# Grouped attention inside a chain of four conditional residual layers: one weighing round for four heads, sums added up before their product, reciprocal by logarithm and exponential

## The diff under test

- `probs` holds a whole group (four key blocks of four heads). One weighing round (`weigh`) multiplies four heads of a key block by their values, in place of two heads with values and ones. GpSimd adds the four blocks of exponentials up (three additions of 128x2048), and one round with ones takes the sums of a group; in the last group of a batch only two blocks are added, and three rounds are taken (`sums`).
- The reciprocal is taken on ScalarE in the sums' bank as Exp(-Ln(x)), in place of VectorE's.
- The scores with the own position are taken with the queries on the partitions (16 columns). Maxima, own weights (high and low part) and a one are gathered in 13 columns for each query block, transposed by TensorE, copied by VectorE from `pv` into the stacked queries of the first head and from there to the other three heads. A matmul with a constant (`spread_self`) spreads the own weight over the partitions, another (`begin_sums`) starts the sums with it.
- Sums, reciprocal and normalisation of a group lie in the next group's tiles; chunks are put into the loop over exponentials (`beside_next`).
- The low parts of queries and keys share one buffer, and the stacks are filled by way of DRAM (six writes of 256 KB, then one read of each whole stack). `wo_s` shares `ts_s`, so Wo's two parts are kept in DRAM and read again for each batch (2 MB). The transformation of the next batch is held in `x2_s`, and VectorE makes both its parts.
- The scale is put into q, and one table set for Ln and Exp is named at the start.

```diff
-        probs = sb("probs", [P, 2, 2, D])
+        probs = sb("probs", [P, C, HG, D])
...
+            def keep(which, s, src, places, ready, count, kept):
+                sp.wait_ge(ready, count)
+                for t in places:
+                    sp.dma_start(qk_rows[s, which, :, t], src[:, :].bitcast(F32)).then_inc(kept, 16)
...
+                    sp.wait_ge(sp_ready, freed)
+                sp.wait_ge(hi_kept, hi_count)
+                sp.wait_ge(lo_kept, lo_count)
+                sp.dma_start(kst[0:ROW_MASK, s].bitcast(F32),
+                             qk_rows[s, 1].rearrange("h t d n -> (t d) h n")).then_inc(kst_in[s], 16)
+                sp.dma_start(qst[0:ROW_MASK, s].bitcast(F32),
+                             qk_rows[s, 0].rearrange("h t d n -> (t d) h n")).then_inc(qst_in[s], 16)
...
+                def prob_tile(g, t):
...
+                        pe.wait_ge(rows_in, HG * group + h0 + 2)
+                        pe.wait_ge(red_ready, TILES * group + TILES + t - 1)
                     else:
-                        pe.wait_ge(red_ready, TILES * group + t - 1)
-                    score_tile(t, lambda j: qst[0:K_MAX, slot, h0 + j, cols(c)],
-                               lambda j: kst[0:K_MAX, slot, h0 + j, :])
+                        pe.wait_ge(probs_ready, TILES * group + t - 1)
+                    for j in range(2):
+                        mm = pe.matmul(sc[t % 2][:, j], kst[0:K_ALL, slot, h0 + j, cols(c)], qst[0:K_ALL, slot, h0 + j, :],
+                                       start=True, stop=True)
+                    mm.then_inc(sp_ready, 1)
+
+                def self_scores(g):
+
+                    group = G * i + g
+                    pe.wait_ge(prod_ready, group + 1)
+                    wait(pe, num_ready, group)
+                    for c in range(C):
+                        mm = pe.matmul(pv[:, HG * c:HG * c + HG], q_f[:, cols(c)], blocks, start=True, stop=True)
+                    mm.then_inc(ss_ready, 1)
+
+                def transpose_rows(g):
+
+                    group = G * i + g
+                    pe.wait_ge(ones_set, 1)
+                    pe.wait_ge(elo_ready, group + 1)
+                    pe.wait_ge(nself_ready, group + 1)
+                    for c in range(C):
+                        mm = pe.transpose(pv[0:ROWS, cols(c)], rows[:, c, :], ident)
+                    mm.then_inc(rowsT_ready, 1)
+
+                def spread_self(g):
+
+                    group = G * i + g
+                    pe.wait_ge(selw_ready, 1)
+                    pe.wait_ge(rows_in, HG * group + 1)
+                    wait(pe, norm_ready, group)
+                    pe.matmul(ms[:, :], selw_r[0:K_SELF, :], qst[0:K_SELF, g % 2, 0, :], start=True, stop=True
+                              ).then_inc(wb_ready, 1)
+
+                def weigh(g, c):
+
+                    group = G * i + g
+                    if c == 0 and g == 0:
+                        pe.wait_ge(v_ready, C * (i + 1))
+                    pe.wait_ge(probs_ready, TILES * group + 2 * c + 2)
+                    for h in range(HG):
+                        row = DH * h
+                        mm = pe.matmul(pv[row:row + DH, :], v_sb[:, c, P * g + row:P * g + row + DH],
+                                       probs[:, c, h], start=(c == 0), stop=(c == C - 1),
+                                       tile_position=(0, row))
+                    mm.then_inc(probs_used, 1)
+
...
+                def add_up(g, c, last_part):
+
+                    for h in range(HG):
+                        row = DH * h
+                        mm = pe.matmul(ms[row:row + DH, :], ones, probs[:, c, h], start=False, stop=last_part,
+                                       tile_position=(0, row))
+                    if last_part:
+                        mm.then_inc(dn_ready, 1)
+
+                def begin_sums(g):
+
+                    pe.wait_ge(u_ready, G * i + g + 1)
+                    pe.matmul(ms[:, :], selw_r[ROW_MASK:K_SELF, :], qst[ROW_MASK:K_SELF, g % 2, 0, :], start=True,
+                              stop=False, tile_position=(ROW_MASK, 0))
+
+                def sums(g):
+
+                    if g < G - 1:
+                        pe.wait_ge(all_ready, (G - 1) * i + g + 1)
+                        add_up(g, 0, True)
+                    else:
+                        add_up(g, 2, False)
+                        add_up(g, 3, False)
+                        pe.wait_ge(pair_ready, G * i + g + 1)
+                        add_up(g, 0, True)
...
-                    for t in range(2):
-                        pe.wait_ge(red_ready, TILES * group + TILES - 1 + t)
-                        prob_scores(t)
-                    for n in range(14, 16):
-                        beside(n)
-                    for t in range(TILES):
-                        c, h0 = t // 2, 2 * (t % 2)
-                        if t == TILES - 1:
-
-                            if g < G - 1:
-                                max_tile(g + 1, 0)
-                            else:
-                                l2_out(i, last, 0, 0)
-                        pe.wait_ge(probs_ready, TILES * group + t + 1)
-
-                        for j in range(2):
-                            row = DH * (h0 + j)
-                            pe.matmul(pv[row:row + DH, :], v_sb[:, c, P * g + row:P * g + row + DH], probs[:, t % 2, j],
-                                      start=(c == 0), stop=(c == C - 1), tile_position=(0, row))
-                        for j in range(2):
-                            row = (DH * (h0 + j) + P // 2) % P
-                            mm = pe.matmul(dn[row:row + DH, :], ones, probs[:, t % 2, j], start=(c == 0),
-                                           stop=(c == C - 1), tile_position=(0, row))
-                        mm.then_inc(probs_used, 1)
-                        if t + 2 < TILES:
-                            prob_scores(t + 2)
-
+                    max_tile(g, 0)
+                    beside_next(1)
+                    self_scores(g)
+                    if g:
+                        begin_sums(g - 1)
+                    max_tile(g, 1)
+                    beside_next(2)
+                    max_tile(g, 2)
+                    beside_next(1)
+                    max_tile(g, 3)
+                    beside_next(2)
+                    max_tile(g, 4)
+                    beside_next(1)
+                    max_tile(g, 5)
+                    beside_next(1)
+                    max_tile(g, 6)
+                    beside_next(2 if g == 2 else 1)
+                    max_tile(g, 7)
+                    beside_next(5 if g == 2 else 4)
+                    transpose_rows(g)
+                    prob_tile(g, 0)
+                    prob_tile(g, 1)
+                    beside_next(2)
+                    if g:
+                        sums(g - 1)
+                    prob_tile(g, 2)
+                    prob_tile(g, 3)
+                    weigh(g, 0)
+                    prob_tile(g, 4)
+                    prob_tile(g, 5)
+                    weigh(g, 1)
+                    prob_tile(g, 6)
+                    spread_self(g)
+                    prob_tile(g, 7)
+                    weigh(g, 2)
+                    beside_next(3 if g == 2 else 1)
+                    weigh(g, 3)
+
+                for m in range(2):
+                    for kc in range(C - 1):
+                        l2_out(i, last, m, kc)
...
+            def reciprocal(i, g):
+
+                group = G * i + g
+                act.wait_ge(dn_ready, group + 1)
+                act.activation(ms[:, :], ms[:, :], ACT.Ln).then_inc(ln_ready, 1)
+                act.wait_ge(ln_ready, group + 1)
+                act.activation(ms[:, :], ms[:, :], ACT.Exp, scale=-1.0).then_inc(recip_ready, 1)
+
...
+                    self_weight(i, g)
+                    if g < G - 1:
+                        self_values(i, g)
                     for t in range(TILES):
...
-
-                            hi(ts_s[:, 0, t - 3], raw_l0(i + 1, t - 3), t_hi)
-                    if g == G - 2 and not last:
-                        hi(wblk[:, 0, 0], raw_l0(i + 1, C), xb_hi)
-                take_results(i, G - 1)
+                        prob_tile(i, g, t)
+                        if g and t == 1:
+                            reciprocal(i, g - 1)
...
+            def add_probs(c, other, ready):
+                pool.tensor_tensor(probs[:, c], probs[:, c], probs[:, other], ALU.add).then_inc(ready, 1)
...
+                    pool.wait_ge(probs_used, C * group + 2)
+                    add_probs(0, 1, pair_ready)
                     if g < G - 1:
...
-                        x_lo_block(i + 1, 0)
-                add_self(i, G - 1)
...
+                        pool.wait_ge(rest_ready, (G - 1) * i + g + 1)
+                        pool.wait_ge(pair_ready, group + 1)
+                        add_probs(0, 2, all_ready)
...
+            def spread_rows(i, g):
+
+                group, s = G * i + g, g % 2
```

(144 more changed lines are left out.)

538 lines of the change are left out of this document (256 added, 282 removed).

## The computation

```python
x = x + einsum('bij,bjk->bik', T[steps - 1], x)                 # layer 0
x = x + einsum('bnh,boh->bno', x, weight[subject]) + bias[subject]   # layer 1
# layer 2: seq1 = x, seq2 = a second input
query = seq2 + b_self
key = concatenate([seq1 + b_prev, seq2 + b_self], 1)
value = concatenate([seq1, seq2], 1)
q, k, v = heads(query @ Wq + bq), heads(key @ Wk + bk), heads(value @ Wv + bv)
score_prev = einsum('bhqd,bhkd->bhqk', q, k[:, :, :l1]) * SCALE
score_self = (q * k[:, :, l1:]).sum(-1, keepdims=True) * SCALE
score_prev = where(mask, score_prev, -inf)                      # by the batch's length
weights = softmax(concatenate([score_prev, score_self], -1))
attn = einsum('bhqk,bhkd->bhqd', weights[..., :-1], v[:, :, :l1])
attn = attn + weights[..., -1:] * v[:, :, l1:]
x = x + attn @ Wo + bo
x = x + einsum('bti,bio->bto', x, W[cat]) + b[cat]              # layer 3
```

## Baseline

| what | value |
|---|---|
| time, median of 3 runs | 1493.45 us (1492.88 to 1493.97) |
| the profiled execution's own time, its span | 1493.22 us, 1491.4 us |
| PE busy (share of the span) | 1421.1 us (95%) |
| DVE busy | 841.3 us (56%) |
| ACT busy | 576.3 us (39%) |
| POOL busy | 379.9 us (25%) |
| granted TensorE clock | 0.995 |
| moved by DMA | 115.26 MB, 77 GB/s |

### One profiled run, no edit

The page is one execution under the profiler, slowest core; times in us unless marked ns, Lnnn a source line. Parts: engine busy times, 40 slices in busy tenths (PEclk is TensorE's granted clock), DMA queues, the critical chain, the costliest instruction groups (busy, mean ns, idle before and its releaser), DMA issues.

```text
span 1491.4 us, 19196 instructions
## 1 busy us (share of the span) xinstructions
PE 1421.1 (95%) x6752; PEld 883.0 (59%) x6752; DVE 841.3 (56%) x889; ACT 576.3 (39%) x790; POOL 379.9 (25%) x288
## 2 busy tenths in 40 slices
PE   6899999999999998999989999899999999999988
PEld 5655467554675456745666455665556555575635
DVE  5456754457644576346763477535774367644653
ACT  4334532355324542245322453234442344423433
POOL 5112331222412234022341132412323123231212
PEclk9999999999999999999999999999999999999989
DMA  6412333223232222322223132331323313231220
GB/s 208 122 47 63 88 96 86 53 64 92 86 93 54 70 70 86 102 56 78 65 83 103 44 80 63 93 93 43 85 57 99 88 43 86 69 100 45 51 64 29
DMA packets 75542, 115.26 MB, mean 77 GB/s; under 512 B 19759, under 2 KB 19887, under 8 KB 75464
## 3 DMA queue, kind: packets, MB, share of 16 engines
q1 hardware_dynamic: 75208, 113.82, 27.8%
q10 hardware_dynamic: 256, 0.26, 0.1%
HBM read 55.02 MB, written 8.41 MB: 43 GB/s over the span
## 4 chain that ended last, share of the span: by engine, by line
PE 74%; DVE 15%; issue 4%; ACT 4%; SPq 1%; POOL 1%; DMA 1%; DVEq 0%; ACTq 0%
PE pv L566 17%; PE sc L464 16%; PE gb L358 13%; PE gb L360 12%; PE gb L359 12%; DVE mx L930 4%; PE dn L513 2%; DVE x_s L821 2%; DVE den L890 2%; DVE xres L866 2%; DVE xres L863 1%; ACT num L627 1%; ACT den L626 1%; PE pv L534 1%; SPq L242 1%
## 5 line engine op out<-in xcount | busy, mean ns | idle before, releaser
L930 DVE TENSOR_REDUCE mx<-sc 128x2 f32<-128x1024 f32 x256 | 301.6, 1223 | 346.6 <-PE sc L464 346.5
L692 ACT ACTIVATE probs<-sc 128x1024 f32<-128x1024 f32 x256 | 258.7, 1024 | 279.2 <-PE sc L464 272.2
L566 PE MATMUL pv<-probs,v_sb 128*32 128x512 f32 x1024 | 270.0, 606 | 0.3 <-ACT probs L692 0.3
L570 PE MATMUL dn<-probs,cst 128*32 128x512 f32 x1024 | 270.2, 606 | 0.0
L464 PE MATMUL sc<-kst,qst 97*128 97x512 f32 x512 | 179.7, 435 | 5.0 <-DVE mx L930 5.0
L464 PEld LDWEIGHTS sc<-qst,kst 98*128 98x128 f32 x512 | 81.5, 189 | 170.2 <-issue 161.6
L464 PE MATMUL sc<-qst,kst 98*128 98x512 f32 x512 | 176.9, 437 | 2.6 <-DMA qst<-negm 2.6
L739 POOL TENSOR_TENSOR wblk<-raw,wblk 128x512 fp32r<-128x512 f32 x92 | 123.7, 1348 | 192.2 <-ACT wblk L598 191.6
L464 PEld LDWEIGHTS sc<-kst,qst 97*128 97x128 f32 x512 | 92.2, 190 | 81.0 <-issue 55.6
L750 POOL TENSOR_TENSOR q_lo<-q_f,q_hi 128x512 fp32r<-128x512 f32 x32 | 42.0, 1312 | 274.1 <-ACT q_hi L602 274.1
L890 DVE RECIPROCAL den<-den 128x512 f32<-128x512 f32 x32 | 107.1, 3346 | 0.3
(11 more groups left out here) (135 smaller groups left out, 2727.0 us busy)
## 6 DMA issues: line engine op xcount, KB each, us to landing
raw<-in_w_blk SPq DMA_DIRECT2D x64, 256.0 KB, 2.8
qst<-q_hi SPq DMA_DIRECT2D x256, 64.0 KB
kst<-k_hi SPq DMA_DIRECT2D x256, 64.0 KB
raw<-in_Tt SPq DMA_DIRECT2D x32, 256.0 KB, 3.1
raw<-in_seqT SPq DMA_DIRECT2D x32, 256.0 KB, 2.7
qst<-q_lo SPq DMA_DIRECT2D x128, 64.0 KB
kst<-k_lo SPq DMA_DIRECT2D x128, 64.0 KB
out_t<-xres SPq DMA_DIRECT2D x32, 256.0 KB, 3.4
```

The costliest lines, as they stand in the source:

```text
L566: pe.matmul(pv[row:row + DH, :], v_sb[:, c, P * g + row:P * g + row + DH], probs[:, t % 2, j], start=(c == 0), stop=(c == C - 1), tile_pos ...
L570: mm = pe.matmul(dn[row:row + DH, :], ones, probs[:, t % 2, j], start=(c == 0), stop=(c == C - 1), tile_position=(0, row))
L692: act.activation(probs[:, t % 2], sc[t % 2][:, :, :], ACT.Exp, scale=SCALE).then_inc(probs_ready, 1)
L930: dve.tensor_reduce(mx[:, c, h0:h0 + 2], sc[t % 2][:, :, :], AX.X, ALU.max).then_inc(red_ready, 1)
```

## On the chip

New time over old: 1.3203, so slower.

| what | value |
|---|---|
| time, median of 4 runs | 1971.62 us (1968.61 to 1975.84) |
| before, median of 4 runs | 1493.62 us (1492.88 to 1493.97) |
| ratio | 1.3203, 95% interval 1.3177 to 1.3229: slower by 32% |
| span of the profiled execution | 1974.0 us |
| granted TensorE clock | 0.878 (before 0.995) |

What follows compares the result with a forecast made beforehand. TensorE was taken to bound the kernel, busy for 1421.1 of 1491.4 us. 98 us less work, less 58 us of net new waits and 8 us of filling, gave 32 us faster: 1460 us, between 1405 and 1512.

Steps and rivals of the forecast that it cites:

- The fill by way of DRAM: Filling the first group of each batch by way of DRAM costs perhaps 8 us more.
- VectorE's maxima keep pace with TensorE: The maxima on VectorE, 1.22 us each, were said to keep pace with TensorE; no loss was counted.
- the 98 us: TensorE's work shrinks by about 98 us: loop 154 less, sums 55 back, own scores' 15 used up by spreading matmuls.
- the loop: Loop over exponentials on TensorE: eight rounds a group become four, four changes fewer, 4.8 us a group, 154 us saved.
- the rounds alone: Weighing rounds of about 1.0 us: eight a group become four, while the sums give back six a batch.
- The own scores: Scores with the own position on TensorE, 34.5 us before: as narrow products they save perhaps 15 us.
- the two spreading products: Two new spreading matmuls on TensorE use up the perhaps 15 us that the own scores save.
- The wait for the transposed rows: Second scores wait directly for a copy out of PSUM and one to three more on VectorE: 2 us a group.
- ScalarE's pace: Loop nearly bound by ScalarE, eight exponentials 8.2 us plus reciprocal and high part: 1 us a group of waits allowed.
- The rival that the prediction priced: Chain from last maximum to copies stalls TensorE 4 us a group, not 2: 64 us more, about 1525; slower 0.20.

## Afterwards

### Why the prediction was wrong

The forecast was 1460 us, a gain of 32 us; the change cost 478 us. Half of that, 239 us, came from one thing: the layout in DRAM of the array through which the stacked queries and keys are now filled. With only this array laid out anew, so that each write of 256 KB is one run of 128 rows and not four runs of 32 (and the reads split to match), the kernel took 1732.4 us in place of 1971.6. About 100 us more hang on GpSimd's additions. Some 158 us are left in the best of the kernels tried, and no run isolates them.

1. **The fill by way of DRAM was put at 8 us in all. This is the step that failed.** The prediction gave a wait only to the first group of each batch, without a row for what a write costs. In those eight groups TensorE waited 25.2 us for the filled stacks (2.3 to 3.4 us each) and 62.5 us for the write of the queries' low part; in the other groups, put at nothing, it waited 109.1 us for that write. In the trace a group's writes run at a DMA share of 0.25 and 93 GB/s, so the write of the queries' low part, behind two others, is over about 10 us after its issue, and the one of the keys' 7 us. With the new layout the share is 0.93, the rate 307 GB/s, and the queries' low part is over 3.9 us after its issue. The Trainium skill's page "DMA: Bandwidth & Descriptors", section "Why a DMA increments its semaphore by 16 and not by 1", says that such a DMA is split over the largest number of engines up to 16 that divides the outermost dimension of both sides. The outermost dimension of the slow write is the 4 heads in DRAM and 128 partitions in SBUF, so by that rule it has 4 of 16 engines; the measured share of 0.25 agrees.

2. **A shared buffer has no term in the prediction.** The keys' low part now waits until the queries' low part has been written out, and it stands in VectorE's order ahead of what the transposes need. TensorE waited 171.6 us there, the 62.5 and the 109.1 together. But the buffer is not the cause by itself: with a buffer of its own and the slow writes kept, the kernel took 1960.9 us, and TensorE waited 178.1 us for the filled stacks; with the writes spread, sharing or not sharing made 11 us (1732.4 and 1721.4 us, the second a single run). The same latency was met at the next place.

3. **GpSimd's additions were put at nothing, without a reason.** They hold up VectorE. The small operation after each maximum, on 2 elements a partition, took 0.16 us alone and 2.31 and 3.34 us beside an addition, ending with it both times; 775 ns in the mean over 256. With direct fills and a buffer of its own the kernel took 1753.7 us with the additions and 1653.6 us with them cut to 8 elements (which leaves most of the sums out): 100 us, single runs. In the changed kernel as it stood, cutting them gave only 39 us, and the wait for the slow write grew by 57. The Trainium skill's page "SBUF — State Buffer", section "SBUF: two separate sides", says that the port pair that VectorE and GpSimd share is locked for the whole instruction, also between a VectorE operation with two SBUF inputs and a GpSimd operation that reads SBUF. This operation has two, and the ends in the two timelines agree, as do the operations on PSUM that weren't held. The prediction said that VectorE's maxima keep pace with TensorE, from the 1.22 us of the maximum alone; the maximum still took 1.22 us, and the step left out what follows it.

4. **The clock has no term in the prediction, so it was taken to stay.** It was 0.995 before. After a wait of 9.3 us it was 0.52 for the 3.2 us that followed, where six matmuls took 2.73 us in place of 1.36. The mean over the changed kernel was 0.878; it was 0.935 with the new layout alone, and 0.949 with direct fills, a buffer of its own and the additions cut. So a wait costs more than its own length: TensorE's idle time rose by 355 us (70 to 425), and its busy time by 128 us although its work shrank. No run separated the clock from the waits, so how the 128 us divide is open.

5. **The work taken from TensorE was less than the 98 us, though the loop gave what was forecast.** At full clock a key block of four heads took 2.13 us (2.36 less 0.23 for the new spreading product) in place of two tiles of 1.66. That is 1.2 us for each of 128 blocks, about 152 us against a forecast of 154 (an estimate from these rows). With direct fills, a buffer of its own and no additions, weighing and sums were busy for 191 us in place of 270. The 79 us agree with the forecast's 80 for the rounds alone, without the changes between kinds of product. What failed are the small terms. The own scores, now narrow, took 34.7 us in that kernel and 31.7 with the new layout, in place of 34.5, where 15 us were expected to go; the two spreading products took 28.5 us, not 15. That leaves about 70 us (an estimate: 98 less 15 and less 13.5).

6. **The wait for the transposed rows and ScalarE's pace were right in kind.** TensorE waited 1.3 us in each of the 32 groups for the copied rows (41.3 us), and 39.1 us for the exponentials: 80 us against 96 allowed. These waits stayed in every run. The rival that the prediction priced, 4 us a group for this chain and 1525 us in all, didn't come.

The rest is not isolated by a run. In the best of these kernels, with direct fills, own buffer and no additions, 1653.6 us still stand against 1495.9. Its trace has 203 us of idle TensorE against 70 before, of which the rows' copies (41.3 us), the exponentials (43.2 us) and the keys' low part (29.3 us) are the largest, and 28 us more of busy time, at a clock of 0.949. Whether the reciprocal on ScalarE or Wo's reading for each batch costs anything was not tried; VectorE waited 162 us for the reciprocal in the changed kernel and 184 us in this one, and how much of that reaches TensorE is open.

### What to carry to other kernels

Before a transfer moves onto a dependent chain, look at how its access patterns divide: the same write of 256 KB, third in its queue, was over 10.4 or 3.9 us after its issue by the array's layout, and the view of stretches showed the slow one as a DMA share of 0.25 while nothing else ran. When a long wait is taken away and the time stays, look whether another wait of the same size has come up behind it; both hung on one slow step here. Work put on GpSimd has to be priced by what VectorE does beside it: here a short VectorE operation with both inputs in SBUF ended only with GpSimd's long one.

### What the runs showed of the hardware

- A write from SBUF to DRAM of 128 rows of 2 KB in four separate runs of 32 ran at a DMA share of 0.25 and 93 GB/s; in one run of 128 rows, with a load beside the first writes, at 0.93 and 307 GB/s.
- A VectorE operation of 128x2 elements with both inputs in SBUF took 0.16 us alone and 2.31 and 3.34 us while GpSimd added 128x2048 elements, and 1.24 us beside a GpSimd subtraction of 128x512. Beside such additions the maxima, read from PSUM, kept their 1.22 us, and a small operation read from PSUM took 0.17 us.
- Matmuls with 4 moving columns and a stationary operand of 128x128 in float32 took 247 to 265 ns each in the records, which overlap. 256 of them were busy for 31.7 to 36.4 us, about as long as 64 of 512 columns (34.5 us).
- After 9.3 us of idle TensorE the granted clock was 0.52 over the next 3.2 us, and 1.00 over the 9.2 us after them.
